# GpSimd makes injections and C products in halves of two states each

### What does this kernel compute?

```python
def mamba_mixer(x, ipw, cw, cb, xpw, dtw, dtb, A_log, Dp, opw):
    ...
    u = jnp.moveaxis(xc, 1, 2)
    xdb = jnp.einsum('ble,re->blr', u, xpw)
    dt_in, Bm, C = jnp.split(xdb, [DT_RANK, DT_RANK + D_STATE], axis=-1)
    dt = jax.nn.softplus(jnp.einsum('blr,er->ble', dt_in, dtw) + dtb)
    A = -jnp.exp(A_log)

    def step(h, inp):
        dt_t, B_t, C_t, u_t = inp
        dA = jnp.exp(dt_t[..., None] * A)
        h = dA * h + (dt_t * u_t)[..., None] * B_t[:, None, :]
        return (h, jnp.einsum('ben,bn->be', h, C_t))
    ...
    y = jnp.moveaxis(ys, 0, 1) + u * Dp
    y = y * jax.nn.silu(z)
    return jnp.einsum('ble,de->bld', y, opw)
```

### What does the change do?

Each injection and each product of GpSimd becomes two instructions, one for the states 0 and 1 and one for the states 2 and 3, each with its own count on the semaphore. VectorE's scans of an even step wait for the first half ahead of state 0 and for the second ahead of state 2. TensorE's summing of an odd step waits for the first half of the product ahead of state 0 and for the second ahead of state 2. The bytes and elements are the same.

```diff
         def await_product(engine, u, k):
 
-            made = hc_vector if by_pool(k) else hc_pool
-            engine.wait_ge(made, PAIRS * outputs(u) + k // 2 + 1)
-
-        def await_injection(engine, u, k):
-            engine.wait_ge(inject_made, PAIRS * u + k // 2 + 1)
+            done = PAIRS * outputs(u) + k // 2 + 1
+            if by_pool(k):
+                engine.wait_ge(hc_vector, done)
+            else:
+                engine.wait_ge(hc_pool, 2 * done)
+
+        def await_injection(engine, u, k, half=1):
+            engine.wait_ge(inject_made, 2 * (PAIRS * u + k // 2) + half + 1)
...
-                await_product(pe, u, k)
+                if by_pool(k):
+                    await_product(pe, u, k)
                 for n in range(GROUP):
+                    if not by_pool(k) and n % 2 == 0:
+                        pe.wait_ge(hc_pool, 2 * (PAIRS * outputs(u) + k // 2) + n // 2 + 1)
                     for t in range(NT):
...
             def recur(u, k, states):
                 first, buf = GROUP * step(u, k), buffer(u, k)
-                if by_pool(k):
-                    await_injection(dve, u, k)
                 for n in states:
+                    if by_pool(k) and n % 2 == 0:
+                        await_injection(dve, u, k, n // 2)
...
-                pool.tensor_tensor(buffer(u, k)[:], dtu[u % 2][:, c:c + 1, :].to_broadcast([P, GROUP, TOK]),
-                                   b_all[POOL_GROUPS.index(g)][:], ALU.mult).then_inc(inject_made, 1)
+                for half in (slice(0, 2), slice(2, 4)):
+                    pool.tensor_tensor(buffer(u, k)[:, half, :], dtu[u % 2][:, c:c + 1, :].to_broadcast([P, 2, TOK]),
+                                       b_all[POOL_GROUPS.index(g)][:, half, :], ALU.mult).then_inc(inject_made, 1)
...
-                pool.tensor_tensor(buffer(u, k)[:], buffer(u, k)[:], c_all[g][:], ALU.mult).then_inc(hc_pool, 1)
+                for half in (slice(0, 2), slice(2, 4)):
+                    pool.tensor_tensor(buffer(u, k)[:, half, :], buffer(u, k)[:, half, :], c_all[g][:, half, :],
+                                       ALU.mult).then_inc(hc_pool, 1)
```

More of the change, by code:

```diff
@@ L845, in take_dt @@
                     act.wait_ge(dtu_made, EC * (v - 1))
-                    act.wait_ge(inject_made, PAIRS * (v - 1))
+                    act.wait_ge(inject_made, 2 * PAIRS * (v - 1))
                     act.wait_ge(dtT_full, EC * (v - 1))
@@ L1093, in inject_first @@
                 dve.tensor_tensor(buffer(0, 0)[:], dtu[0][:, 0:1, :].to_broadcast([P, GROUP, TOK]), b_all[0][:],
-                                  ALU.mult).then_inc(inject_made, 1)
+                                  ALU.mult).then_inc(inject_made, 2)
             def make_first_diagonals(i):
@@ L1229, in inject @@
                 if n == 2:
-                    pool.wait_ge(inject_made, 1)
+                    pool.wait_ge(inject_made, 2)
                 if g == 0 or n == 2:
```

### Where does the old version spend its time?

One profiled execution on the slowest core, in us unless ns is written; L12 is line 12 of the kernel. 1 busy time (PEld: TensorE's weight loads), 2 busy tenths in 40 slices (PEclk: granted clock), 3 DMA queues, 4 the chain that ended last, 5 costly groups with the idle time before them and its releaser, 6 DMA issues. The chain is left out here.

```text
span 1189.7 us, 14809 instructions; the slowest of 8 cores (1173.1 to 1189.7 us)
## 1 busy us (share of the span) xinstructions
PE 981.9 (83%) x5600; PEld 781.7 (66%) x5600; DVE 966.3 (81%) x914; ACT 679.8 (57%) x1071; POOL 564.8 (47%) x159
## 2 busy tenths in 40 slices
PE   9969978896889778896989788977787567768996
PEld 6556757764787567665776577756663257657885
DVE  4798599988999699979998899869797799964413
ACT  5655744576556745585457645674699465421431
POOL 2165346664666356664765366645541347631000
PEclk9678768997999889998999789987898678978999
DMA  5800136003510335003500461022642740634000
GB/s 165 214 1 1 6 99 191 34 3 72 179 35 1 56 115 175 1 3 109 175 1 21 72 205 49 1 38 89 229 141 57 153 130 1 160 127 131 1 1 20
DMA packets 54570, 97.01 MB, mean 82 GB/s; under 512 B 34080, under 2 KB 40480, under 8 KB 46944
## 3 DMA queue, kind: packets, MB, share of 16 engines
q1 hardware_dynamic: 50832, 84.49, 25.7%
q0 software_dynamic: 3664, 11.53, 3.3%
HBM read 92.87 MB, written 3.26 MB: 81 GB/s over the span
## 5 line engine op out<-in xcount | busy, mean ns | idle before, releaser
L1238 POOL TENSOR_TENSOR hx<-dtu,b_all 128x2048 f32<-128x2048 f32 x63 | 287.3, 4561 | 430.0 <-PE bank L598 179.5
L620 PE MATMUL bank<-diag_b,dtuT 128*128 128x128 f32 x2048 | 293.1, 307 | 85.8 <-DVE hx L1123 85.5
L620 PEld LDWEIGHTS bank<-diag_b,dtuT 128*128 128x128 f32 x2048 | 279.6, 219 | 109.6 <-issue 83.8
L598 PE MATMUL bank<-ident,hx 128*128 128x128 f32 x1792 | 237.5, 291 | 55.3 <-DVE hx L1144 35.7
L1249 POOL TENSOR_TENSOR hx<-hx,c_all 128x2048 f32<-128x2048 f32 x56 | 253.4, 4525 | 45.7 <-DVE hx L1127 43.1
L598 PEld LDWEIGHTS bank<-ident,hx 128*128 128x128 f32 x1792 | 220.4, 152 | 64.3 <-DVE hx L1144 37.4
L901 ACT ACTIVATE bank<-dt,aneg 128x512 f32<-128x512 f32 x256 | 169.1, 686 | 99.7 <-DVE hx L1127 99.1
L1123 DVE TENSOR_TENSOR_SCAN hx<-bank,hx 128x512 f32<-128x512 f32 x128 | 146.9, 1201 | 31.8 <-ACT bank L901 31.8
L901 ACT ACTIVATE hx<-dt,aneg 128x512 f32<-128x512 f32 x256 | 167.6, 710 | 0.1
L1127 DVE TENSOR_TENSOR_SCAN hx<-hx,hlast,bank 128x512 f32<-128x512 f32 x128 | 154.1, 1259 | 15.0 <-ACT hx L901 15.0
L1123 DVE TENSOR_TENSOR_SCAN hx<-bank,hlast,hx 128x512 f32<-128x512 f32 x128 | 154.1, 1259 | 13.8 <-ACT bank L901 13.6
(11 more groups left out here) (126 smaller groups left out, 1087.2 us busy)
## 6 DMA issues: line engine op xcount, KB each, us to landing
c_all<-bc_rows SPq DMA_DIRECT2D x28, 1024.0 KB, 9.0
b_all<-bc_rows SPq DMA_DIRECT2D x16, 1024.0 KB, 12.4
diag_b<-diag_rows SPq DMA_DIRECT2D x14, 1024.0 KB, 7.4
c_all<-h_dram SPq DMA_DIRECT2D x8, 1024.0 KB, 5.2
h_True<-h_dram POOLq DMA_DIRECT2D x2, 4096.0 KB, 22.5
win<-w_in_dram SPq DMA_DIRECT2D x4, 1024.0 KB, 5.7
c_all<-w_dram SPq DMA_DIRECT2D x3, 1024.0 KB, 10.5
w_True<-w_dram POOLq DMA_DIRECT2D x3, 1024.0 KB, 15.0
```

What stands on the lines that cost most here:

```text
L598: i = pe.matmul(ysum[c % 2][:, t * P:(t + 1) * P], buffer(u, k)[:, n, t * P:(t + 1) * P], ident[:], is_transpose=True, start=False, stop=( ...
L620: i = pe.matmul(slot[n][:, t * P:(t + 1) * P], dtuT[:, t, c * P:(c + 1) * P], diag_b[:, (PE_GROUPS.index(g) * GROUP + n) * NT + t, :], sta ...
L1238: pool.tensor_tensor(buffer(u, k)[:], dtu[u % 2][:, c:c + 1, :].to_broadcast([P, GROUP, TOK]), b_all[POOL_GROUPS.index(g)][:], ALU.mult).t ...
```

### What were the times without the change?

| what | before |
| --- | --- |
| median of 3 runs | 1193.73 us (1187.97 to 1248.41) |
| profiled execution: its time | 1191.55 us |
| its span, slowest core (core 6) | 1189.7 us |
| spans of the eight cores | 1173.1 to 1189.7 us |
| busy: TensorE matmul | 981.9 us (83%) |
| busy: VectorE | 966.3 us (81%) |
| busy: ScalarE | 679.8 us (57%) |
| busy: GpSimd | 564.8 us (47%) |
| GpSimd injections (L1238) | 63 instructions, 287.3 us |
| GpSimd products (L1249) | 56 instructions, 253.4 us |

### What was expected?

The prediction took VectorE and TensorE to share the bound within the stages. It summed 2 us (TensorE) plus 5 us (shorter holds) minus 1 us (extra instructions) to about 6 us less: 1187 us, range 1173 to 1201.

### Faster or slower?

Change in run time: +1.1%.

| what | before | after |
| --- | --- | --- |
| median time | 1195.06 us (6 runs) | 1206.99 us (6 runs) |
| ratio after / before | | 1.0107, 95% interval 1.0075 to 1.0140 |
| profiled execution: its time | 1191.55 us | 1206.72 us |
| mean span of its eight cores | 1180.8 us | 1192.5 us |
| mean granted clock of its eight cores | 0.886 | 0.873 |

A forecast was written before the change was run, and what follows sets the result against it.

The forecast's parts named there:

- the scans never wait for an injection: VectorE's scans wait for ScalarE's decays, as injections run three steps ahead; the earlier first half buys nothing directly.
- VectorE and TensorE are busy for about nine tenths of a stage: Within the stages VectorE and TensorE share the bound, each busy about nine tenths of the time; GpSimd under half.
- the halved product helps TensorE by about 2 us: TensorE's 7 waits on GpSimd's product: 8 of 16 transposes run early, saving at most 7 us, perhaps 2 on the path.
- VectorE instructions are held until a GpSimd instruction ends: VectorE's products and state saves sometimes last nearly one 4.5 us GpSimd instruction longer; excess 17 us and 20 us.
- shorter instructions give VectorE 10 us back, of which 5 on the path: Half-length GpSimd instructions make holds of VectorE about half as long: 10 us of VectorE time back, 5 on the path.
- a second half that catches VectorE: Second halves holding the next VectorE instruction; in the strongest adverse case 56 times 0.3 us, giving about 1210 us.
- a second instruction costs 0.1 us: 119 more GpSimd instructions at an estimated 0.1 us: GpSimd busy 12 us more, mostly off the path, 1 us back.

### Why was the prediction wrong?

The forecast was 6 us faster, 1187 us; the kernel became 12 us slower, 1207 us. **The main cause is a changed order between VectorE and GpSimd in three places**: the product of step 3 in the stages 1, 3 and 5. There VectorE's product of the next step waits for GpSimd's to end. Cut in two, GpSimd's product lets VectorE's in between its halves and ends after 6.71 us instead of 4.53. TensorE waits for it, then ScalarE, then VectorE. With these three products alone cut in two, the stretch behind (from the first scan of step 4 to the first scan of step 7) took 30.8 us in these stages instead of 28.8, and the kernel lost 8.2 us with a margin of 3 us (5.8 us at a second reading) once the spans of its cores and of the kernel before were read at the same mean granted clock, "at equal clock" for short. With the three whole again, and all else as changed, the stretch took 28.8 us, and of the 13.9 us that the change costs in the stages 1 to 5 (by mean stage times at clocks of 1.2 and 2.4 GHz alone) 9.2 came back.

- **That the scans never wait for an injection, so that its early half buys nothing directly**: right as far as the waits show. VectorE's list has no wait on GpSimd's `hx` after the change either. The step that VectorE and TensorE are busy for about nine tenths of a stage reads TensorE a little high: in the stages 2 and 3 it was busy for 0.85 and 0.87, VectorE for 0.89 and 0.90. Injections alone in halves gave spans 3 us shorter at one reading of equal clock and none at the other, so what they are worth stays open.
- **That the halved product helps TensorE by about 2 us**: this step failed too, on the path. The total of that wait fell by 2 us on the slowest core (19.6 to 17.6 us), but by 0.6 us in the mean over the cores. The size of the help was right: about 0.9 us a time is won by the 8 early transposes. But in the three places GpSimd's product ends 2.2 us later, so at full clock the sum ended 1.3 us later (7.9 instead of 6.5 us after the start of GpSimd's product). The prediction counted how early the first half is there, when what releases the work behind it is the end of the second.
- **That VectorE instructions are held until a GpSimd instruction ends**: right as it stands. The longest save fell from 4.38 to 2.41 us. But the longest product did not get shorter (6.71 us before, 6.93 us after, over all cores), since in the last stage a product was held through both halves.
- **That shorter instructions give VectorE 10 us back, of which 5 on the path**: this is the main step that failed. In the mean over the cores VectorE's products gave back 3.4 us, its `dt * u` products another 3.2 us, and the saves took 1.6 us; VectorE was busy for 960.8 us instead of 965.6. None of it was 5 us on the path: a hold is not taken away, it changes sides. Of the 3.2 us that VectorE's product was held in each of the three places, 2.0 were saved and 2.0 appeared as a hold of GpSimd's second half (4.39 instead of 2.36 us). I had priced a second half that catches VectorE (it happens: in step 2 of the first stage it holds VectorE's product for 2.1 us on all cores, where nothing held it before), and not VectorE's instruction that catches the second half. The side that lost was the one that TensorE waited for. And VectorE's busy time was not what set the time: with the three products whole it was busy for 973 us, more than before and more than with the change, and that kernel was faster than both at equal clock.
- **That a second instruction costs 0.1 us**: no row showed this term; 0.19 us was measured (4.71 against 4.525 us). It isn't the main cause: with 116 of the 119 pairs the kernel was 4.2 us faster than before at equal clock. It need not be free: a memset of 0.24 us ahead of each of the 119 whole instructions cost 7.1 us at equal clock, by a way that stays open.
- **The granted clock was left out.** In the profiled executions its mean over the cores fell from 0.886 to 0.873, and 0.01 went with about 7 us in the executions here, so some 9 of the 12 us are lost at the lower clock. At equal clock 1 to 3 us are left, where the three parted products cost 5 us or more and the other pairs give 4 us back. In part the lower clock has the same cause: in the three places TensorE's idle time before the rest of the sum grew from 2.2 to 3.3 us, and the clock of the stretch was 0.89 in 27 of 46 stretches with the product in halves and in none of 66 with it whole. For the stages 2 and 4 (128.8 to 132.3 us) it is only likely: with the three products whole they took 130.4 us in 6 stretches, with the three alone in halves 132.0 in 2, which is too few where the same stage takes 127.5 to 130.4 us on different cores of the kernel before. How much of the lower clock outside the three places belongs to them stays open.

The Trainium skill, "SBUF — State Buffer", section "Who interferes with whom", has a rule for the hold: a VectorE instruction with two inputs in SBUF contends with a GpSimd instruction that reads SBUF for a pair of ports that one of them holds exclusively, and the order of issue decides which is blocked. The traces agree with the hold: VectorE's product lasted 5.51 us instead of 2.29 beside GpSimd's, GpSimd's half 4.39 instead of 2.36 beside VectorE's, and the scans, which take one of their inputs from PSUM, kept their 1.26 us. With the order they agree in the three places alone: in step 10 of the last stage VectorE's product had started before GpSimd's second half on all 8 cores, and the half went first all the same.

The Trainium skill, "TensorE: Matmul & The Clock Gate", section "HAM oscillation — how this bites in real kernels", says that idle stretches of TensorE bring its clock down, so that the work behind them starts at half speed. The traces agree in direction: only with the longer idle time ahead of the sum did stretches fall to 0.89. Its length alone doesn't decide it, since behind the same 3.3 us 19 of 46 stretches had 0.94 or full clock.

### What carries over to other kernels?

An instruction that holds another engine and is cut in two can let that engine in between: the other gains, and the cut work ends later by nearly the length of the one let in (2.0 us for a product of 2.3 us). So before cutting, ask in each place where both meet who waits for which end; leave whole what a third engine waits for. Here three whole products out of 56 were enough to take back most of the loss. That cutting pays where the held engine is the critical one is argued, and was not tried alone. And a difference of 1% in a kernel whose TensorE clock moves has to be read at equal clock as well as in total, stretch by stretch.

### What did the runs show of the hardware that was not expected?

- Who comes first behind a half is not fixed. In the three stages, on all 8 cores, VectorE's waiting product came before GpSimd's second half, which was already next in its queue and was held for 2.0 us each time. But in step 10 of the last stage both halves ran first on all 8 cores, though VectorE's product had been waiting since 1.4 us after the start of the first half (on one core since 0.1 us ahead of it). It ended after 5.4 us or more; why the order differs there is open. Core 1 of the changed kernel:

```profile
1039.26 4.69 POOL L1257 TENSOR_TENSOR hx<-hx,c_all 128x1024 f32<-128x1024 f32 x2
...
1040.65 5.46 DVE L1150 TENSOR_TENSOR hx<-hx,c_all 128x2048 f32<-128x2048 f32 x1
```

- A state save of 128 x 4 elements, 0.23 us alone, can be held nearly as long as a product: 4.36 us before. Cutting GpSimd's instructions halved the maximum, and yet the 64 saves together took 36.5 us instead of 34.3 on the slowest core, since more of them were held: over all cores 201 of 512 lasted over 0.33 us, and 106 before.
- The lengths of the stretches come in a few sharp values. With the product whole they are 28.7 to 29.2 us at a granted clock of 0.94, and 27.3 to 27.6 us at full clock; with it in halves 30.3 us at 0.94, 31.1 to 31.5 us at 0.89, and 28.7 us at full clock. With TensorE's idle time 1 us longer, the stretch was at 0.89 in 27 of 46 cases and in the others not.
